# A decoder layer on eight cores: cross-attention scores in 32 by 32 tiles of masked keys, and copies moved to ScalarE

## The chip, the cores and the metric

The kernel runs on the 8 cores of one Trainium2 chip. Each core takes 4 of the 32 sequences and has all the weights, so the cores share nothing but the memory. The metric is the device time of the slowest core in microseconds (us); lower is better.

## What is computed

One layer, in float32, over 32 sequences of 128 rows with 256 features and 16 heads of 16 features:

```python
x = layernorm(x + self_attn(x))            # RMS-normed q, k; y minus its part along v; w_proj
x = layernorm(x + cross_attn(x, ctx))      # Wq, Wk, Wv with biases; blocks of 8 rows
x = layernorm(x + ffn(x))                  # silu(x @ w_gate.T) * (x @ w_up.T) @ w_down.T, int weights
# cross_attn: query row i sees only the 8 context rows of its own block of 8, per head:
scores = einsum('bhnqd,bhnkd->bhnqk', q, k) / sqrt(16)      # n: 16 blocks in 128 rows
out = einsum('bhnqk,bhnkd->bhnqd', softmax(scores), v)
```

## The kernel before

A core treats its four sequences as four row tiles t = 0 to 3 of 128 rows; P is 128, D is 256, C is 2 (halves of the features). Every engine runs a list of steps that is written out by hand at the end of its block: a step such as `cross_max(t)` waits on semaphores, issues its instructions and signals. An engine takes its steps strictly in the order of its list, so a step that waits holds all that stand behind it. SP (SyncE) issues every DMA, in one list too, into one queue.

The stages, with the engines and lines of the kernel before:

- **Self-attention.** On PE `qk(t)` (L859), `vv(p)` for pairs of tiles, `turn_qk(t)` (L884, transposes of the normalised queries and keys), `scores(t)` (L896), `weighted_values(t, half)` (L923), `turn_yt` (L932), `turn_y` (L938), `proj`. VectorE (DVE) sums squares (L576), refines the root (L593 to L598), normalises (`normalise`, L606), copies the queries out of PSUM with a parity mask (`query_feat`, L619), and takes the value's direction out of y (`remove_value`, six instructions from L635 on). ScalarE (ACT) squares, takes roots and exponentials and makes the other PSUM copies.
- **Cross-attention keys and values.** `key(p)` on PE makes keys for two tiles; ACT's `key_out(p)` (L369) adds the key bias and copies them to `k_t_in`. SP's `spread_keys` (L235) then copies them with 8 DMAs into `k_heads`, which GpSimd (POOL) has zeroed with one memset (L552): head by head, 16 partitions of its own, zeros elsewhere. `value(p)` makes values, DVE's `value_out` (L744) adds the value bias, SP's `store_values` (L240) and `spread_values` (L251) carry them through memory into `v_heads`.
- **Cross-attention proper.** `turn_x1` (L956), `query` (PE), `query_out` (DVE, L753, adds the query bias), `cross_scores` (PE), `cross_max` (DVE, L684 the maximum and L688 the difference), `cross_exp` (ACT), `turn_weights` (L1021), `weights_out` (ACT), `cross_values` (L1032), `residual2` (DVE, from L697 on), `norm2`, `turn_x2`.
- **FFN.** `gate_up(u, m)` and `down(u, m)` for two halves u of the rows and six groups m of hidden units; ACT turns the integer weights to float (`weights_float`, L377) and does `gate` and `hidden_top`, DVE does `hidden` (L720), `hidden_rest` (L727) and at the end `residual3` (L733) and `norm3` (L660).

`cross_scores(t)` works on groups g of 32 rows (four blocks of 8). Four matmuls (L1007, bf16) first put -1e30 where a row and a key are of different blocks, 512 columns each. Eight float32 matmuls (L1013) then add the scores: 32 query columns are the weights, all 128 partitions of `k_heads` stream through, 256 columns each. All sixteen heads of a tile stand in the one PSUM bank `X_BANK[t]`.

The functions that the change touches:

Of the kernel before, what the change touches and what calls it, by code (L numbers as in the profile page):

```python
# [14 lines left out]
ALU = mybir.AluOpType  # L15
# [3 lines left out]
P = 128  # L19
# [17 lines left out]
NQ = H // QUAD  # L37
XW = DH + 1
# [8 lines left out]
REFINE = 3  # L47
YSTEPS = 5
# [5 lines left out]
T_BANK = ((1, 3), (6, 6), (4, 4), (5, 5))  # L54
S_BANK = 0
Y_BANK = (6, 4, 5, 6)
X_BANK = (7, 0, 1, 2)
# [3 lines left out]
X2_BANK = (3, 4, 7, 0)  # L61
GU_BANKS = (5, 6)
DOWN_BANK = (3, 4, 1, 2)


def decoder_layer(nc, x_feat, x_rows, ctx_feat, w_qkv, w_proj, w_q, w_kv, b_q, b_kv, w_gate, w_up, w_down, out):
# [23 lines left out]
    with ctx:  # L90
# [7 lines left out]
        bias_qk = place("bias_qk", [P, 2, C], F32)  # L98
        bias_v = place("bias_v", [P, D], F32)
# [4 lines left out]
        off_block = place("off_block", [P, NG, GB, BLK], BF16)  # L104
# [33 lines left out]
        k_t_in = place("k_t_in", [P, C, NT, P], F32)  # L138
        k_heads = place("k_heads", [P, C, NT, HC, P], F32)
# [35 lines left out]
        def flat(ap):  # L175
            return ap.rearrange("p c t -> p (c t)")

# [10 lines left out]
        def _(sp):  # L188
# [40 lines left out]
            def spread_keys():  # L229

                sp.wait_ge(sem("k_t_out"), C * PAIRS)
                sp.wait_ge(sem("k_zero"), 1)
                for h in range(HC):
                    rows = slice(DH * h, DH * (h + 1))
                    sp.dma_start(k_heads[rows, :, :, h, :], k_t_in[rows, :, :, :]).then_inc(sem("k_heads"), 16)  # L235

# [34 lines left out]
            load_rows(0)  # L271
            load_ffn(1)
            load_wxq()
            load_rows(1)
            load_rows(2)
            load_ctx(2)
            load_rows(3)
            load_ctx(3)
            load_ffn(2)
            load_wproj()  # L280
            spread_keys()
            store_values(0)
            store_values(1)
            spread_values(0)
            spread_values(1)
            spread_values(2)
# [6 lines left out]
        def _(act):  # L293
# [32 lines left out]
            def key_feat(t):  # L326

                act.wait_ge(sem("qk_turned"), t + 1)
                if t >= 2:
                    act.wait_ge(sem("scores_done"), t - 1)  # L330
                act.activation(flat(k_f[:, t % 2, :, :]), ps[:, T_BANK[t][1], D:2 * D], ACT.Copy).then_inc(sem("k_out"), 1)

# [30 lines left out]

            def key_out(p):

                act.wait_ge(sem("bias"), 48)
                act.wait_ge(sem("k_t_done"), p + 1)
                for c in range(C):
# [840 lines left out]
```

## Time and profile before

| | us |
|---|---|
| median of 3 runs (lowest to highest) | 86.1 (86.01 to 86.22) |
| the profiled execution, its own time | 86.48 |
| its span on the slowest core, from the first to the last instruction | 84.7 |
| spans of all eight cores | 83.8 to 84.7 |

The profile is of the slowest core of one execution. Busy PE means that a matmul is somewhere in the array: back to back matmuls overlap, so the length of a step is best read from its start to the start of the step behind it. A DMA's landing time runs from its issue to the completion of its last byte. The rows that matter stand below the change.

### The profile page before, as it was taken

To read this page: it belongs to the slowest core of one execution; us is meant where nothing else is said; L and a number is where in the kernel's file an instruction comes from. 1 tells how busy PE (TensorE), PEld (TensorE's weight loads), DVE (VectorE), ACT (ScalarE), POOL (GpSimd) and SP (SyncE) were. 2 spreads that over 40 slices of the span, in tenths; PEclk is the share of its full clock that TensorE was granted. 3 is DMA by queue.
4 is the path that set the end of the run, shared out by engine and by line. 5 is a ranking of instruction groups with operands and counts; after the bars stand their busy time and mean duration, and the time that the engine had idled before them with its cause. 6 is when DMAs were issued, how large, how long until landed. Compare 5 with 4: busy or idle time off the path is not lost.

```text
span 84.7 us, 1976 instructions; the slowest of 8 cores (83.8 to 84.7 us)
## 1 busy us (share of the span) xinstructions
PE 74.7 (88%) x739; PEld 55.0 (65%) x739; DVE 61.7 (73%) x155; ACT 43.4 (51%) x85; POOL 22.2 (26%) x53
## 2 busy tenths in 40 slices
PE   2999999999999999999999859977999999999300
PEld 1224478366768787787694448626889999999200
DVE  2980353946696477699998978899979977886870
ACT  6000427359949295943401349978975563575000
POOL 5999930050000002203303212130033100430160
PEclk9999999999999999999999999999999999999965
DMA  0979987999686000045641557400000000000113
GB/s 19 189 165 267 311 84 123 333 307 318 201 258 213 7 0 8 0 100 104 192 130 21 49 61 80 63 1 0 0 8 0 0 0 0 0 8 4 62 48 137
DMA packets 8426, 8.20 MB, mean 97 GB/s; under 512 B 3424, under 2 KB 7392, under 8 KB 8416
## 3 DMA queue, kind: packets, MB, share of 16 engines
q1 hardware_dynamic: 8416, 8.07, 39.0%
q8 instruction: 6, 0.10, 0.6%
q14 instruction: 4, 0.03, 0.2%
HBM read 6.46 MB, written 1.08 MB: 89 GB/s over the span
## 4 chain that ended last, share of the span: by engine, by line
PE 48%; DMA 18%; SPq 17%; DVE 8%; ACT 3%; issue 2%; POOLq 1%; POOL 0%; ACTq 0%
PE ps L848 23%; DMA bias_qk<-in_b_kv 10%; PE ps L1074 7%; SPq L235 6%; DMA v_scratch<-v_tok 4%; PE ps L896 4%; PE ps L923 4%; DMA v_heads<-v_scratch 4%; SPq L251 3%; SPq L190 2%; PE ps L859 2%; PE ps L1032 2%; ACT k_t_in L369 2%; DVE x_max L684 2%; DVE x_exp L688 2%
## 5 line engine op out<-in xcount | busy, mean ns | idle before, releaser
L507 POOL TENSOR_SCALAR ve<-mv 128x1 f32<-128x1 f32 x12 | 2.7, 227 | 35.2 <-DVE mv L655 35.0
L518 POOL TENSOR_TENSOR v_unit<-v_one,v_inv 128x256 f32<-128x256 f32 x4 | 2.4, 620 | 22.5 <-DVE y_tok L648 16.4
L340 ACT ACTIVATE e<-ps 128x1024 f32<-128x1024 f32 x8 | 7.8, 1028 | 1.0 <-PE ps L896 1.0
L859 PE MATMUL ps<-wqkv,x_in 128*128 128x512 f32 x16 | 7.5, 599 | 0.0
L509 POOL TENSOR_TENSOR rstd<-ve,minus_half 128x1 f32<-128x1 f32 x12 | 7.0, 582 | 1.0
L404 ACT ACTIVATE silu<-ps 128x256 f32<-128x256 f32 x12 | 4.6, 385 | 4.5 <-PE ps L848 4.4
L552 POOL MEMSET k_heads<- 128x8192 f32 x1 | 6.9, 6927 | 0.0
L1084 PE MATMUL ps<-warm 128*128 128x512 f16 x11 | 5.5, 648 | 1.5 <-DVE warm L757 1.5
L848 PE MATMUL ps<-x_hi,wgate 128*128 128x256 f32 x24 | 6.7, 301 | 0.1
L1074 PE MATMUL ps<-wdown,hid_hi 128*128 128x256 f32 x24 | 6.2, 294 | 0.0
L848 PE MATMUL ps<-x_lo,wup 128*128 128x256 f32 x24 | 6.2, 283 | 0.0
L419 ACT ACTIVATE hid_hi<-hidden_f 128x256 fp32r<-128x256 f32 x12 | 5.0, 416 | 2.4 <-DVE hidden_f L720 2.4
L848 PE MATMUL ps<-x_lo,wgate 128*128 128x256 f32 x24 | 6.2, 281 | 0.0
L848 PE MATMUL ps<-x_hi,wup 128*128 128x256 f32 x24 | 6.2, 280 | 0.0
L576 DVE TENSOR_REDUCE sums<-squares 128x32 f32<-128x512 f32 x4 | 2.7, 681 | 4.6 <-ACT squares L299 4.6
L720 DVE SCALAR_TENSOR_TENSOR hidden_f<-ps,silu 128x256 f32<-128x256 f32 x12 | 5.0, 417 | 1.5 <-ACT silu L404 1.2
L1074 PE MATMUL ps<-wdown,hid_lo 128*128 128x256 f32 x24 | 6.0, 282 | 0.0
L299 ACT ACTIVATE squares<-ps 128x512 f32<-128x512 f32 x4 | 2.4, 597 | 6.7 <-PE ps L859 6.7
L727 DVE TENSOR_TENSOR hid_lo<-hidden_f,hid_hi 128x256 fp32r<-128x256 f32 x12 | 4.9, 418 | 0.9 <-ACT hid_hi L419 0.9
L653 DVE BATCH_NORM_STATS2 st<-x_tok 128x6 f32<-128x256 f32 x12 | 5.1, 428 | 0.4
L859 PEld LDWEIGHTS ps<-wqkv,x_in 128*128 128x128 f32 x16 | 3.0, 190 | 3.4 <-issue 3.4
L660 DVE TENSOR_SCALAR x_tok<-x_tok,mv,rstd 128x256 f32<-128x256 f32 x12 | 4.5, 407 | 0.5 <-POOL rstd L509 0.4
(100 smaller groups left out, 186.3 us busy)
## 6 DMA issues: line engine op xcount, KB each, us to landing
wqkv<-in_w_qkv SPq DMA_DIRECT2D x3, 256.0 KB, 5.3
raw<-in_w_gate SPq DMA_DIRECT2D x1, 768.0 KB, 10.1
raw<-in_w_up SPq DMA_DIRECT2D x1, 768.0 KB, 12.0
raw<-in_w_down SPq DMA_DIRECT2D x1, 768.0 KB, 5.4
v_scratch<-v_tok SPq DMA_DIRECT2D x2, 272.0 KB, 3.4
v_heads<-v_scratch SPq DMA_DIRECT2D x16, 34.0 KB, 2.8
x_in<-in_x_feat SPq DMA_DIRECT2D x4, 128.0 KB, 6.0
ctx_in<-in_ctx_feat SPq DMA_DIRECT2D x4, 128.0 KB, 6.9
```

The costliest lines, as they stand in the source:

```text
L235: sp.dma_start(k_heads[rows, :, :, h, :], k_t_in[rows, :, :, :]).then_inc(sem("k_heads"), 16)
L340: act.activation(e32[:, t % 2, half, :], ps[:, b:b + 2, :].rearrange("p b n -> p (b n)"), ACT.Exp, scale=SCORE_SCALE / 4).then_inc(sem("ex ...
L419: act.activation(hid_hi[:, m, :, :].rearrange("p t k -> p (t k)"), hidden_f[:, k % 2, :], ACT.Copy)\
L509: pool.tensor_tensor(rstd[n - 1][:, t:t + 1], ve[n - 1][:, t:t + 1], minus_half[:, :], ALU.pow)\
L552: pool.memset(k_heads[:, :, :, :, :], 0.0).then_inc(sem("k_zero"), 1)
L653: dve.bn_stats(st[n - 1][:, t, :], src).then_inc(sem(f"st{n}"), 1)
L720: dve.scalar_tensor_tensor(hidden_f[:, k % 2, :], ps[:, GU_BANKS[k % 2], 2 * P:4 * P], DEQUANT * DEQUANT, silu[:, k % 2, :], ALU.mult, ALU ...
L727: dve.tensor_tensor(hid_lo[:, m, :, :].rearrange("p t k -> p (t k)"), hidden_f[:, k % 2, :], f32(hid_hi[:, m, :, :]).rearrange("p t k -> p ...
L848: i = pe.matmul(dst, lhs, rhs, start=n == 0, stop=n == len(parts) - 1)
L859: i = pe.matmul(ps[:, QK_BANK[t], :], x_in[:, t, c, :], wqkv[:, c, 0:2 * D], start=c == 0, stop=c == C - 1)
L1074: i = pe.matmul(ps[:, DOWN_BANK[2 * u + t], 0:D], part[:, m, t, :], wdown[:, m, :], start=m == 0 and part is hid_hi, stop=m == M - 1 and p ...
L1084: pe.matmul(ps[:, WARM_BANK, 0:WARM_COLS].rearrange("p (n s) -> p n s", s=2), warm[:, WARM_COLS // 2 - P // 2:WARM_COLS // 2 + P // 2], turns,
```

## The change

- **Scores.** The keys are no longer spread by DMA. `key_out(p)` on ACT writes them twice into `k_m`, once times each column of `parity` (1 and 0 by turns of 16 partitions), so that in each strip of 32 partitions one copy holds the even head and one the odd. `cross_scores(t)` now runs 32 by 32 tiles, a strip s of 32 partitions and a group g of 32 rows each: 16 mask matmuls of 128 columns and 32 score matmuls of 64 columns, into four banks (one for each strip) that all four t share. The memset of `k_heads` and the 8 DMAs are gone.
- **Copies.** `query_feat`, `value_out` and `query_out` go from DVE to ACT. The value bias is added later: `add_value_bias(t)` on POOL adds it to the residual rows. A new DVE step `key_bias` makes the masked key biases.
- **Residual.** `residual2(t)` does its reciprocal and its product in two halves each.
- **Order.** All lists are written anew. The biases are loaded ahead of tiles 2 and 3 of x, the four PSUM banks of several steps change.

```diff
 # SP
             load_wxkv()
+            load_bias()
             load_x(2)
+            load_wproj()
+            load_rows(0)
             load_x(3)
-            load_bias()
...
-            spread_keys()
 # ACT
             def key_out(p):
-                act.wait_ge(sem("bias"), 48)
                 act.wait_ge(sem("k_t_done"), p + 1)
+                if p == 0:
+                    act.wait_ge(sem("bias_km"), 2)
                 for c in range(C):
-                    act.activation(k_t_in[:, c, 2 * p:2 * p + 2, :].rearrange("p t k -> p (t k)"),
-                                   ps[:, KEY_BANK[p], 2 * c * P:2 * (c + 1) * P], ACT.Identity, bias=bias_qk[:, 1, c:c + 1])\
+                    for n in range(2):
+                        act.activation(k_m[:, c, n, 2 * p:2 * p + 2, :].rearrange("p t k -> p (t k)"),
+                                       ps[:, KEY_BANK[p], 2 * c * P:2 * (c + 1) * P], ACT.Identity,
+                                       bias=bias_km[:, n, c:c + 1], scale=parity[:, n:n + 1]).then_inc(sem("k_t_out"), 1)
 # POOL
-            pool.memset(k_heads[:, :, :, :, :], 0.0).then_inc(sem("k_zero"), 1)
+            def add_value_bias(t):
...
+                pool.tensor_tensor(x1_tok[:, t, :], x1_tok[:, t, :], bias_v[:, :], ALU.add).then_inc(sem("x1_biased"), 1)
 # DVE
+            def key_bias():
+                dve.wait_ge(sem("parity"), 10)
+                dve.wait_ge(sem("bias"), BIASES)
+                for n in range(2):
+                    dve.tensor_scalar(bias_km[:, n, :], bias_qk[:, 1, :], parity[:, n:n + 1], None, ALU.mult)
 # PE, cross_scores(t)
+                else:
+                    pe.wait_ge(sem("x_less_max"), t)
                 for g in range(NG):
-                    pe.matmul(ps[G * g:G * (g + 1), X_BANK[t], :], off_block[:, g, :, :].rearrange("b n k -> b (n k)"),
+                    for s in range(STRIPS):
+                        rows = slice(VW * s, VW * (s + 1))
+                        pe.matmul(ps[G * g:G * (g + 1), XS_BANK + s, 0:QUAD * G],
...
                 for c in range(C):
                     for g in range(NG):
-                        rows = slice(G * g, G * (g + 1))
-                        i = pe.matmul(ps[rows, X_BANK[t], c * D:(c + 1) * D], xq[:, t % 2, c, rows],
-                                      k_heads[:, c, t, :, rows], start=False, stop=c == C - 1)
+                        toks = slice(G * g, G * (g + 1))
+                        for s in range(STRIPS):
+                            rows = slice(VW * s, VW * (s + 1))
+                            i = pe.matmul(ps[toks, XS_BANK + s, 2 * c * G:2 * (c + 1) * G], xq[rows, t % 2, c, toks],
+                                          k_m[rows, c, :, t, toks], start=False, stop=c == C - 1)
```

How the lists change, at the places that the prediction speaks of. SP's list before, from the cross-attention weights on (`x_in` are tiles of x, `raw` the FFN weights, `x_tok` here the residual rows):

```order
L213 DMA wxkv<-in_w_kv 128x1024
L190 DMA x_in<-in_x_feat 128x256 x2
L207 DMA bias_v<-in_b_kv 128x256
L209 DMA bias_qk<-in_b_q 128x2x1
L209 DMA bias_qk<-in_b_kv 128x2x1
L226 DMA raw_119<-in_w_gate 128x1536
```

And with the change:

```order
L220 DMA wxkv<-in_w_kv 128x1024
L214 DMA bias_v<-in_b_kv 128x256
L216 DMA bias_qk<-in_b_q 128x2x1
L216 DMA bias_qk<-in_b_kv 128x2x1
L197 DMA x_in<-in_x_feat 128x256
L223 DMA wproj<-in_w_proj 128x512
L201 DMA x_tok<-in_x_rows 128x256
L197 DMA x_in<-in_x_feat 128x256
```

The three bias loads moved ahead of tiles 2 and 3 of x. DVE's list at the start of the self-attention, with the change (L631 sums the squares of a tile, L648 to L653 refine, L661 normalises, L787 is `key_bias`):

```order
L631 TENSOR_REDUCE sums<-squares 128x32
L648 TENSOR_TENSOR rs_sq<-rs_82 128x32
L650 SCALAR_TENSOR_TENSOR rs_u<-sums,rs_sq 128x32
L653 SCALAR_TENSOR_TENSOR rs<-rs_u,rs_82 128x32
L631 TENSOR_REDUCE sums<-squares 128x32
L661 TENSOR_TENSOR qk_n<-ps,rs 128x512
L787 TENSOR_SCALAR bias_km<-bias_qk,parity 128x2 x2
L648 TENSOR_TENSOR rs_sq<-rs_82 128x32
```

Before, tile 0 was normalised right behind its refinement; now the sum of tile 1 stands between them, and behind the normalisation a step that waits for the biases. DVE's list where the cross-attention passes into the FFN, with the change (L724 and L729 are `cross_max`, L738 begins `residual2`, L764 is `hidden`, L755 `x2_rest`):

```order
L724 TENSOR_REDUCE x_max<-ps 128x16
L729 TENSOR_TENSOR x_exp<-ps,x_max 128x4x4x32
L700 TENSOR_SCALAR x_tok<-x_tok,mv_94,rstd_100 128x256
L755 TENSOR_TENSOR x_lo<-ps,x_hi 128x2x128 x2
L738 RECIPROCAL x_inv<-ps 128x8 x2
...
L764 SCALAR_TENSOR_TENSOR hidden_f<-ps,silu 128x256
L738 RECIPROCAL x_inv<-ps 128x8 x2
...
L764 SCALAR_TENSOR_TENSOR hidden_f<-ps,silu 128x256
```

Here `residual2(3)` moved from behind to ahead of `hidden(0, 1)`, and the four `query_out` that stood among these steps are gone.

## Rows read from the trace of the kernel before

**Rows 1.** The page's part 1: busy us, share of the span, instructions.

```profile
PE 74.7 (88%) x739; PEld 55.0 (65%) x739; DVE 61.7 (73%) x155; ACT 43.4 (51%) x85; POOL 22.2 (26%) x53
```

**Rows 2.** Timeline of PE, middle: start, length, engine, line, instructions, [idle before, releaser].

```profile
40.77 0.60 PE L932 MATMUL ps<-identf,yt 128*128 128x128 f32 x4
...
44.32 0.40 PE L1007 MATMUL ps<-own_block,off_block 128*32 128x512 bf16 x4
...
49.70 0.68 PE L1032 MATMUL ps<-v_heads,p_t 128*32 128x68 f32 x32 [1.25 <-DMA v_heads<-v_scratch]
...
63.76 0.28 PE L848 MATMUL ps<-x_hi,wgate 128*128 128x256 f32 x1
...
78.88 0.27 PE L1074 MATMUL ps<-wdown,hid_lo 128*128 128x256 f32 x1
```

**Rows 3.** Timeline of PE near the start.

```profile
12.26 0.63 PE L884 MATMUL ps<-identf,qk_n 128*128 128x128 f32 x4
12.73 1.89 PE L848 MATMUL ps<-ctx_in,wxkv 128*128 128x256 f32 x8
14.46 1.88 PE L859 MATMUL ps<-wqkv,x_in 128*128 128x512 f32 x4
16.17 0.60 PE L884 MATMUL ps<-identf,qk_n 128*128 128x128 f32 x4
17.10 1.99 PE L848 MATMUL ps<-wqkv,x_in 128*128 128x256 f32 x8 [0.33 <-ACT k_t_in L369]
```

**Rows 4.** DMA issues of SP: columns as in the page's part 6, us to landing last.

```profile
bias_qk<-in_b_kv SPq DMA_DIRECT2D x1, 1.0 KB, 8.5
```

**Rows 5.** Timeline of SP: issues, start and length.

```profile
4.92 1.23 SPq L190 DMA_DIRECT2D x_in<-in_x_feat  x2
...
7.70 0.47 SPq L209 DMA_DIRECT2D bias_qk<-in_b_kv  x1
```

**Rows 6.** A window of 1 us: busy us of five engines, PE clock, DMA share, GB/s.

```profile
12.00:13.00 1.00, 0.92 (x7) 0.74 (x7) 0.12 (x1) 0.78 (x2) 0.00 (x0) 1.00 0.79 32
```

**Rows 7.** Timeline of DVE near the start: the first sum and the first normalisation.

```profile
9.41 0.69 DVE L576 TENSOR_REDUCE sums<-squares 128x32 f32<-128x512 f32 x1 [3.41 <-ACT squares L299]
...
11.43 0.69 DVE L606 TENSOR_TENSOR qk_n<-ps,rs 128x512 f32<-128x512 f32 x1
```

**Rows 8.** Instructions of L1007, L1013 and L1032: ns min/median/max, first and last start.

```profile
L1007 PE MATMUL ps<-own_block,off_block x16: 389/390/390, 44.3 to 55.3; 128*32 128x512 bf16 x16
L1013 PE MATMUL ps<-k_heads,xq x64: 379/379/379, 44.5 to 56.2; 128*32 128x256 f32 x64
L1032 PE MATMUL ps<-v_heads,p_t x128: 220/221/247, 49.7 to 62.5; 128*32 128x68 f32 x128
```

**Rows 9.** Timeline of PE: one `cross_scores`, its score part.

```profile
46.80 1.04 PE L1013 MATMUL ps<-k_heads,xq 128*32 128x256 f32 x16
```

**Rows 10.** Timeline of DVE in the cross-attention.

```profile
41.48 0.42 DVE L635 TENSOR_TENSOR y_tmp<-ps,v_unit 128x256 f32<-128x256 f32 x1
...
50.44 0.26 DVE L697 RECIPROCAL x_inv<-ps 128x16 f32<-128x16 f32 x1 [0.40 <-PE ps L1032]
...
52.11 0.18 DVE L655 BATCH_NORM_AGGREGATE mv<-st 128x2 f32<-128x6 f32 x1
...
62.61 0.42 DVE L720 SCALAR_TENSOR_TENSOR hidden_f<-ps,silu 128x256 f32<-128x256 f32 x1
```

**Rows 11.** One window of DVE: length, busy us (instructions), clock, DMA share, GB/s.

```profile
41.48:63.03 21.55, 19.06 (x50) 1.00 0.31 50
```

**Rows 12.** Timeline of DVE at the end.

```profile
78.96 0.42 DVE L733 TENSOR_TENSOR x_tok<-ps,x_tok 128x256 f32<-128x256 f32 x1 [0.27 <-PE ps L1074]
```

**Rows 13.** Timeline of ACT: a copy without and one pair with a bias.

```profile
16.21 0.84 ACT L369 ACTIVATE k_t_in<-ps,bias_qk 128x256 f32<-128x256 f32 x2 [1.57 <-DMA bias_qk<-in_b_kv]
...
26.78 0.39 ACT L331 ACTIVATE k_f<-ps 128x256 f32<-128x256 f32 x1
```

**Rows 14.** One window of ACT, columns as in rows 11.

```profile
17.50:33.00 15.50, 10.71 (x19) 1.00 0.52 168
```

More of the change, by code:

```diff
@@ L98, in decoder_layer @@
         bias_qk = place("bias_qk", [P, 2, C], F32)
+        bias_km = place("bias_km", [P, 2, C], F32)
         bias_v = place("bias_v", [P, D], F32)
@@ L782, in _ @@
             residual1(1)
-            value_out(1)
             norm1(0)
             norm1(1)
+            residual1(2)
             remove_value(3)
-            query_out(0)
-            residual1(2)
-            query_out(1)
+            norm1(2)
             cross_max(0)
@@ L792, in _ @@
             cross_max(1)
-            norm1(2)
             norm1(3)
             residual2(0)
-            query_out(2)
-            residual2(1)
-            query_out(3)
             cross_max(2)
             norm2(0)
+            residual2(1)
+            cross_max(3)
             norm2(1)
-            cross_max(3)
             x2_rest(0)
@@ L806, in _ @@
             hidden(0, 0)
+            residual2(3)
+            hidden(0, 1)
             hidden_rest(0, 0)
-            hidden(0, 1)
-            residual2(3)
             hidden(0, 2)
+            norm2(2)
+            norm2(3)
             hidden_rest(0, 1)
             hidden(0, 3)
-            norm2(2)
-            norm2(3)
             hidden_rest(0, 2)
-            hidden_rest(0, 3)
             hidden(0, 4)
@@ L836, in _ @@
             hidden_rest(1, 5)
-            norm3(0)
+            residual3(1)
             residual3(2)
@@ L1091, in _ @@
             qk(2)
+            scores(0)
             turn_qk(1)
             vv(1)
-            scores(0)
             qk(3)
-            value(0)
-            scores(1)
+            turn_qk(2)
             weighted_values(0, 0)
             weighted_values(0, 1)
-            turn_qk(2)
-            key(1)
-            turn_qk(3)
-            scores(2)
+            scores(1)
+            value(0)
             turn_yt(0)
             weighted_values(1, 0)
+            turn_qk(3)
             weighted_values(1, 1)
+            scores(2)
+            key(1)
+            turn_yt(1)
+            turn_y(0)
             weighted_values(2, 0)
             weighted_values(2, 1)
-            turn_yt(1)
-            turn_y(0)
             scores(3)
@@ L1125, in _ @@
             query(1)
+            cross_scores(0)
             turn_y(3)
-            cross_scores(0)
+            turn_x1(2)
             proj(3)
```

328 lines of the change are left out of this document (169 added, 159 removed).

## The prediction

> **What bounds the kernel now.** First the busy shares: PE is busy for 88% of the span, VectorE (DVE) for 73%, ScalarE (ACT) for 51% [rows 1]. The reader is to see that PE's list is the first suspect and that DVE has little slack. Then PE's timeline: from its warm-up to its last matmul at 78.88 us it stops for only a few waits, the longest 1.25 us at 49.70, where `cross_values(0)` waits for the values' DMA [rows 2]; a shorter one, 0.33 at 17.10, goes back to the key bias, whose DMA lands 8.5 after its issue at 7.70, at 16.2 [rows 3, 4, 5]. So a step added or delayed on PE ahead of 41 us is paid in full. Between 41.5 and 63.0 it is less plain: DVE is busy for 19.06 of 21.55 there [rows 11], as long as PE, and its last result, `hidden(0, 1)` at 62.61 to 63.03 [rows 10], is what `gate_up(0, 3)` on PE needs, which starts at 63.76 [rows 2]. Here both engines bound. Behind it the FFN is PE's alone, and the tail is DVE's and the store's.
>
> I take the change by these three stretches, each against the profiled execution (86.48 us, 0.38 above the median of 86.1), and give the result against the median: a difference in one is a difference in the other.
>
> **The start, ahead of 41 us: +0.7.** Two edits delay PE here. `normalise(0)` started at 11.43; now the sum of tile 1 stands ahead of it, 0.69 long [rows 7], some 0.6 from start to start. So it ends near 12.65 where it ended at 12.1, and `turn_qk(0)` starts at 12.7, not 12.26; `key(0)` takes its 1.73 (12.73 to 14.46) [rows 3] and PE is ready for `qk(2)` near 14.9. It must have tile 2 of x, and that load now stands behind the biases. What do these cost the queue? In 12 to 13 us, when they pass, the DMA engines are 79% busy and move 32 GB/s [rows 6]: tiny and repeated packets, which hold all that stands behind them. Two tiles (256 KB) less ahead of them let them pass some 0.9 earlier, so the last bias lands near 15.3 and tile 2, next in the queue, near 15.6. Then `qk(2)` starts at 15.6 for 14.46: 1.14 later. The other side: `turn_qk(1)` at 16.17 is 0.47 long by the step of the same kind at 12.26, and PE then had nothing until 17.10, a hole of 0.46 [rows 3]; `scores(0)`, which moves up to this place, fills it. Net +0.7. Bounds: if the biases pass no sooner than before, another 0.9 is lost; if tile 2 is there in time, only the 0.45 of the late normalisation counts against that hole, and nothing is lost. I take the middle value, as the load's order in the queue is certain. `key_bias`, which blocks DVE until the bias lands, ends near 15.6; `normalise(1)` follows by 17.0 and PE wants it at 18.4. It costs nothing.
>
> Does ACT keep up? From 17.5 to 33 it was busy for 10.71 of 15.5 [rows 14]. Into this stretch come three `query_feat` (two instructions each, 0.4 to 0.47 long by the copies without and with a per-partition operand [rows 13], so 0.75 a step with their overlap, 2.25), one `value_out` (0.5), and one weight conversion (1.4, moved from later): 14.9 of 15.5. So ACT is nearly full but does not decide; the price is zero as long as no step there is 0.6 longer in all. The copies with two per-partition operands in `key_out` have no row; 0.47 with one is the nearest. The Trainium skill (ScalarE: Activation LUTs, What ACT_TABLE_LOAD costs) gives about 93 ns for each such operand, which agrees with 0.47 against 0.39 here; by it the eight pieces of `key_out` would cost 0.8 more in all, and the sum would stay as it is.
>
> **The middle, 41 to 63 us: from +0.7 to -0.6.** What the scores cost first. Before, four mask matmuls of 390 ns pass in 0.40 [rows 2, 8], so matmuls in different tiles start a few ns apart; sixteen of 379 ns take 1.04, four to a tile [rows 9, 8]; a step of both is 1.2. Now 80 instructions go to 16 tiles, five each. From below: the 32 matmuls of `cross_values` take 0.68, each 221 ns, eight to a tile [rows 2, 8], so one tile gives (0.68 - 0.22) / 7 = 66 ns a matmul; five are 0.33, and with the first's 0.22 a step is 0.55. From above: count those 32 as one stream, 15 ns each, and 80 take 1.4. I take 0.7, near the lower end, as the rows show independent tiles. That frees 0.5 on PE in each of four steps, but it is not the gain itself, since DVE has the longer list.
>
> DVE's list: `proj(2)` ends where `turn_yt(3)` starts, 40.77 [rows 2], with the lag 41.5, and `residual1(2)` opens the stretch. To the 19.06 busy us of before [rows 11] (they include that step, 1.0) the change does this. Out: four `query_out` of 0.42, 0.38 each with overlap, -1.5; `hidden_rest(0, 0)`, which now follows, -0.4. In: `residual2(3)`, 1.85 by the one at 50.44 to 52.29 [rows 10], less 0.1 overlap, +1.75; the halves of four `residual2`, two small instructions more each, 0.2 a step (half of the 0.26 of a reciprocal of 16 columns is fixed at least), +0.8. That is 19.7. The idle part was 2.49. The query's and value's waits in it go; what stays are hand-overs and the loop through PE and ACT between `norm2(1)` and `x2_rest(1)`: 1.7 by my count. 41.5 + 19.7 + 1.7 = 62.9, with a little for the wait on `proj(3)` 63.1. `gate_up(0, 3)` starts at 63.15, not 63.76: -0.6, with `residual2(3)` already done.
>
> The 1.25 on the DMA goes: with the spread keys' eight issues out of SP's list, `store_values(0)` waits only for `value_out(0)` near 28 and `v_heads` of tile 0 is there long before 48. The key spread itself held nobody. What is late next is DVE, as counted. POOL's `add_value_bias` has no price: POOL is busy for 26% [rows 1] and adds tiles 0 to 2 before `residual2(0)` comes to its addition.
>
> **FFN and tail: -0.2.** The same matmuls stand behind 63.76 in both. Before they take 15.4 to the last end (78.88 + 0.27) [rows 2], some 0.7 of it waits on `hidden` and `hid_lo`; with DVE rid of `residual2(3)` I count 0.3 back. At the end `residual3(1)`, 1.0, moves behind the last `hidden_rest`, and PE has one `down` more to cover it: `residual3(2)`, at 78.96 before [rows 12], comes 0.1 later against PE's end.
>
> **Sum:** -0.6 - 0.3 + 0.1 = -0.8; 86.1 - 0.8 = **85.3 us**. A measurement here tells about 0.2% (0.17 us) from no change.
>
> **Rivals.**
> 1. *The small tiles come out one after another* (slower). If 80 instructions pass at 15 ns or slower, a step is 1.4. The first, ahead of `cross_max(0)`, is paid with 0.6, and as the four steps now share four banks and each waits for `x_less_max` of the one before, DVE and PE take turns: about 0.3 more in each of the other three. +1.5, so 86.8. It decides from about 1.1 a step, where the gain is gone. For it: no row has 32 by 32 tiles. Against: rows 8 and 9. The Trainium skill (TensorE: Matmul & The Clock Gate, Back-to-back issue gap) says that starts are never closer than about 25 ns however short the matmul; by that a step would be 2.2 and the kernel, estimated from it, near 89. The trace speaks against it across tiles: 32 in 0.68 is 15 ns [rows 2].
> 2. *Tile 2 of x comes as late as the bias came* (+0.9: 86.2, hardly a change). For it: the bias packets, not the bytes ahead, may set the time.
> 3. *The start costs nothing* and the cover holds (-0.7: 84.6). For it: only the slowest of 16 DMA engines holds tile 2.
> 4. *The change does nothing where it matters*: the spread keys gated nobody, and if the idle 2.49 of DVE stays, the middle gives 0.8 back: 86.1.
>
> **Chances.** Forecast 0.55, with its own range of 84.4 to 86.0; rival 1 0.13, 0.02 of it the 25 ns; rival 2 0.12; rival 3 0.12; rival 4 0.08. Faster: 0.55 and 0.12 less a tail, 0.65. Same: 0.11, from rivals 4 and 2. Slower: 0.24. The range reaches from rival 3's spread to rival 1: 84.0 to 86.9.
>
> **What would show it.** Right: `qk(2)` near 15.6 behind a wait on a DMA; a `cross_scores` step of 0.5 to 0.9 on PE; `query_out` gone from DVE and `hidden(0, 1)` ending near 63; no DMA wait ahead of `cross_values(0)`; the last matmul near 78.2. Wrong: a score step over 1.1, PE waiting on ACT between 20 and 40, or a wait over 1 us inside the FFN.

## The result: slower by 2.8%

The changed kernel takes 88.56 us (median of four, 88.23 to 88.83), the kernel before 86.1: a ratio of 1.0284 [1.0249 to 1.0319], 2.46 us slower, outside the range. The profiled execution took 88.23, with a span of 86.4 on the slowest core. When e13 to e16 ran, TensorE's granted clock fell to 0.81 for 8 to 15 us, between 12 and 38 us of their traces, and the kernel before took 88.50 beside them, so their ratios stand for that clock alone.

The page of after, busy shares and the queue that brings PE its program:

```profile
PE 74.2 (86%) x979; PEld 56.2 (65%) x979; DVE 58.8 (68%) x155; ACT 51.2 (59%) x107; POOL 18.8 (22%) x62
...
q8 instruction: 8, 0.13, 0.7%
```

DVE has indeed less to do (68% for 73%, [rows 1]), and PE is busy for the same 74 us, with 240 matmuls more. Neither is busy for longer than before; the 2 us are idle time. PE's timeline in the start, after:

```profile
12.73 0.63 PE L909 MATMUL ps<-identf,qk_n 128*128 128x128 f32 x4 [0.54 <-DVE qk_n L661]
...
14.92 1.88 PE L884 MATMUL ps<-wqkv,x_in 128*128 128x512 f32 x4
...
40.09 1.13 PE L873 MATMUL ps<-wproj,yf 128*128 128x256 f32 x4
```

`turn_qk(0)` stands at 12.73 as forecast, but `qk(2)` follows at 14.92, with no wait on tile 2 of x; on this core the step at 15.6 was not there. Against [rows 3] that is 0.46 later. PE's timeline in the middle, after:

```profile
44.00 0.28 PE L1034 MATMUL ps<-own_block,off_block 32*32 32x128 bf16 x16
44.07 0.91 PE L1043 MATMUL ps<-k_m,xq 32*32 32x64 f32 x64
...
47.01 0.27 PE L1034 MATMUL ps<-own_block,off_block 32*32 32x128 bf16 x16
47.08 0.49 PE L1043 MATMUL ps<-k_m,xq 32*32 32x64 f32 x21
48.57 0.67 PE L1043 MATMUL ps<-k_m,xq 32*32 32x64 f32 x43 [1.00 <-issue]
...
52.34 0.66 PE L1043 MATMUL ps<-k_m,xq 32*32 32x64 f32 x40 [0.22 <-issue]
...
56.38 0.66 PE L1051 MATMUL ps<-identf,x_exp 128*128 128x128 f32 x4 [0.77 <-ACT x_exp L413]
...
59.79 0.44 PE L1070 MATMUL ps<-identf,x_tok 128*128 128x128 f32 x2 [0.85 <-DVE x_tok L700]
...
65.78 0.39 PE L873 MATMUL ps<-x_hi,wgate 128*128 128x256 f32 x1 [0.71 <-DVE hidden_f L764]
```

The 1.25 on the DMA [rows 2] is gone. A score step takes 0.98 from its first start to its last end where 1.27 was needed before [rows 2, 8, 9], and 1.04 from its start to the start of the step behind it where that was 1.19; the forecast had 0.7 for 1.2. So the tiles free 0.15 to 0.3 a step and not 0.5. In the middle of step 1 stands a new thing: 1.00 in which PE waited for nothing that the profile shows ("issue"). `gate_up(0, 3)`, the last line, starts at 65.78; forecast 63.15, before 63.76. DVE between `residual1(2)` and the end of `hidden(0, 1)`, as a window (columns as in [rows 11]) and in four rows of its timeline:

```profile
41.71:65.72 24.01, 19.60 (x57) 1.00 0.12 15
```

```profile
49.28 0.69 DVE L724 TENSOR_REDUCE x_max<-ps 128x16 f32<-128x512 f32 x1 [1.06 <-PE ps L1043]
...
55.68 0.28 DVE L738 RECIPROCAL x_inv<-ps 128x8 f32<-128x8 f32 x2 [0.71 <-PE ps L1062]
...
63.49 0.27 DVE L738 RECIPROCAL x_inv<-ps 128x8 f32<-128x8 f32 x2
...
65.33 0.39 DVE L764 SCALAR_TENSOR_TENSOR hidden_f<-ps,silu 128x256 f32<-128x256 f32 x1
```

The reader is to see that 19.60 busy us are the 19.7 of the forecast, and that the idle part, 24.01 less 19.60, is 4.41 where the forecast had 1.7. From `gate_up(0, 3)` to PE's last end it takes 15.0 (15.4 before), and the tail 0.1 more, both as forecast.

One core is not the kernel. Over the eight cores `gate_up(0, 3)` starts at 62.66 to 63.76 before and at 64.18 to 65.78 after, and the slowest core of before, whose rows stand ahead of the prediction, had met the bias and the values late. Against a quiet core of before (62.66; quiet is here and below a core on which PE met no late load and kept its clock) the forecast's 63.15 was no gain but a loss of 0.5. The last matmul of `proj(2)`, the last `proj` ahead of the scores, starts at 39.96 on a quiet core before and at 40.61 after.

### The profile page after: what moved, and what is told of

It reads as the page before. It is cut to its first block, busy times and chain, and to the rows that moved or that the text cites. A ratio compares the mean times of both kernels' runs of the same rounds, so it can differ in the third digit from the quotient of the medians.

```text
span 86.4 us, 2483 instructions; the slowest of 8 cores (84.8 to 86.4 us)
## 1 busy us (share of the span) xinstructions
PE 74.2 (86%) x979; PEld 56.2 (65%) x979; DVE 58.8 (68%) x155; ACT 51.2 (59%) x107; POOL 18.8 (22%) x62
## 4 chain that ended last, share of the span: by engine, by line
PE 56%; DVE 18%; DMA 7%; ACT 7%; issue 5%; SPq 1%; POOL 1%; POOLq 1%
PE ps L873 24%; DMA ctx_in<-in_ctx_feat 7%; PE ps L1108 6%; PE ps L884 6%; PE ps L1098 3%; PE ps L1043 3%; DVE st L693 3%; PE ps L1051 3%; PE ps L921 2%; DVE sums L631 1%; ACT L439 1%; PE ps L909 1%; DVE hidden_f L764 1%; PE ps L948 1%; PE ps L957 1%
## 5 line engine op out<-in xcount | busy, mean ns | idle before, releaser
L631 DVE TENSOR_REDUCE sums<-squares 128x32 f32<-128x512 f32 x4 | 2.7, 685 | 6.2 <-ACT squares L297 6.2
L764 DVE SCALAR_TENSOR_TENSOR hidden_f<-ps,silu 128x256 f32<-128x256 f32 x12 | 5.1, 422 | 2.2 <-ACT silu L434 1.6
L700 DVE TENSOR_SCALAR x_tok<-x_tok,mv,rstd 128x256 f32<-128x256 f32 x12 | 5.3, 457 | 1.4 <-POOL rstd L549 1.4
L873 PEld LDWEIGHTS ps<-x_hi,wgate 128*128 128x128 f32 x24 | 4.5, 188 | 1.7 <-DVE hidden_f L764 0.9
L1043 PE MATMUL ps<-k_m,xq 32*32 32x64 f32 x256 | 4.2, 225 | 1.2 <-issue 1.2
```

Source lines behind the costliest of these rows:

```text
L700: return dve.tensor_scalar(x, x, mv[n - 1][:, t, 0:1], rstd[n - 1][:, t:t + 1], ALU.subtract, ALU.mult)
L764: dve.scalar_tensor_tensor(hidden_f[:, k % 2, :], ps[:, GU_BANKS[k % 2], 2 * P:4 * P], DEQUANT * DEQUANT, silu[:, k % 2, :], ALU.mult, ALU ...
L873: i = pe.matmul(dst, lhs, rhs, start=n == 0, stop=n == len(parts) - 1)
L1043: i = pe.matmul(ps[toks, XS_BANK + s, 2 * c * G:2 * (c + 1) * G], xq[rows, t % 2, c, toks], k_m[rows, c, :, t, toks], start=False, stop=c ...
```

## Experiments

Ratios are to the kernel before on the same chip, with 95% intervals.

### The hole inside a score step: e1, e2, e5, e6, e9

e1 cuts each warm-up matmul into four, which moves all of PE's program by 33 matmuls:

```diff
-                pe.matmul(ps[:, WARM_BANK, 0:WARM_COLS]..., turns, ...)
+                for part in range(4):
+                    cols = slice(part * WARM_COLS // 8, (part + 1) * WARM_COLS // 8)
+                    pe.matmul(ps[:, WARM_BANK, 0:WARM_COLS]...[:, cols, :], ..., turns[:, cols, :], ...)
```

> The changed kernel with one edit: each of the 11 warm-up matmuls of 512 columns is cut into four of 128, so that 33 more matmuls (and weight loads) stand in PE's program ahead of everything, and nothing else differs. Theory A, that the hole inside cross_scores(1) (1.00 us on the slowest core, 0.45 to 1.00 on five of eight) is PE waiting for its next piece of program: 16 KB of program are some 127 matmuls with their loads, the holes in steps 1 and 2 lie 127 matmuls apart, and the piece's DMA lands 1.3 to 1.5 us before PE goes on. Then the seam moves from the 38th matmul of step 1 to about the 5th, the seam ahead of it from the start of step 0 to about 39.8 us, where PE runs slowly, and both holes go; the slowest core falls to what the cores without a hole take, 85.1 of 86.4, and the time to about 87.3 (ratio to the kernel before about 1.015). Rival B, that the hole belongs to the 32 by 32 tiles or their four banks: it stays behind the 37th matmul of step 1, and the time stays near 88.5 (1.028).

88.34 us, 1.0257 [1.0212 to 1.0302]. PE's timeline of its slowest core, step 1:

```profile
47.56 0.23 PE L1034 MATMUL ps<-own_block,off_block 32*32 32x128 bf16 x4
48.58 0.27 PE L1034 MATMUL ps<-own_block,off_block 32*32 32x128 bf16 x12 [0.78 <-issue]
48.62 0.89 PE L1043 MATMUL ps<-k_m,xq 32*32 32x64 f32 x64
```

The hole moved by exactly 33 matmuls, from behind the 37th to behind the 4th. So it sits at a place of the program and not at a tile or a bank: PE waits for program. But it did not go: on four cores the piece started at 40.3 to 42.9 and there is no hole, on the other four at 45.1 to 46.3, and there is. The packets of queue 8 in the trace of after fit, core by core (us):

```
core   piece starts  took  landed   hole in step 1, until
0      44.99         1.79  46.78    0.73, 48.08
1      46.31         0.90  47.21    1.00, 48.65
3      44.85         1.28  46.13    0.18, 47.53
4      44.83         1.97  46.80    0.73, 48.08
5      44.76         1.69  46.45    0.45, 47.79
6      45.22         1.82  47.05    1.00, 48.57
2, 7   44.69-44.76   0.92-1.09  45.68-45.78  none
```

PE goes on 1.3 to 1.5 after the piece of 16 KB has landed. A piece is some 127 matmuls with their loads, as that many lie between the places in steps 1 and 2: 43 of step 1, 44 of `turn_weights`, `query` and `cross_values`, 40 of step 2. On core 6 the 127 ahead of the place in step 1 ran from 43.69 to 47.57, in 3.9 us, where the 127 ahead of those had taken 11.3; there PE ran dry. Even on the cores without a listed hole (1, 3, 5, 7) the place in step 2 costs something: that step is 1.19 long on them, and 1.46 with the hole of 0.22 on cores 0, 2, 4 and 6. Why a piece starts when it does no run shows.

e2 writes a step's masks with four matmuls (row strips of 128 columns) in place of sixteen:

```diff
-                for g in range(NG):
-                    for s in range(STRIPS):
-                        pe.matmul(ps[G * g:G * (g + 1), XS_BANK + s, 0:QUAD * G], off_block[rows, :, :]..., own_block..., ...)
+                for s in range(STRIPS):
+                    pe.matmul(ps[:, XS_BANK + s, 0:QUAD * G], off_block[rows, :, :, :]..., own_block..., ...)
```

> The changed kernel with the masks of a step written by four matmuls of 32 rows by 128 columns instead of sixteen of 32 by 32: 68 matmuls a step, 48 fewer in all. Theory A (program fetch): the seam in step 1 moves from the 38th matmul to about the 62nd of 68, PE comes there only 0.2 later, so the hole is some 0.2 shorter and the hole of step 2 goes with its seam to query(3); a step costs 0.05 to 0.1 less; time about 88.0 (ratio 1.022). Theory C, that the tiles' own throughput (0.9 a step for 80 matmuls, 11 ns each) is the loss: a step falls to 0.77 and the time by about 0.5, to 88.0, with the hole unchanged. Told apart by where the hole lies and by the length of a step.

88.56, 1.0303 [1.0278 to 1.0329]: nothing gained. The hole stood behind the 49th matmul of step 1, 0.58 to 0.98 long on three cores and 0.13 to 0.16 on four more; the 62nd was my miscount, as only step 0's twelve lie ahead of step 1, and 37 + 12 is 49. A step without a hole was 1.02 long to its last end, no shorter than the 0.97 to 0.98 with sixteen masks, so theory C's 0.77 failed too.

e5 moves the spread of the later values:

```diff
+            sp.wait_ge(sem("x_scored"), 1)
             spread_values(2)
             spread_values(3)
```

> The changed kernel with one wait more on SP: the spread of the values of tiles 2 and 3 (eight DMAs, issued from 41.3 to 44.9 in the changed kernel) waits until cross_scores(0) is done, about 45.0, so it is issued from 45.2 to 48.8; cross_values(2) wants tile 2 at 55 or later. Theory H, that PE's piece of program comes late because the spread's packets of 272 B hold up the DMA engine that carries it (it starts at 44.7 to 46.3 and takes 0.9 to 2.0, and a core has a hole in cross_scores(1) where it lands after 46.4): the piece starts by 44.7 on all cores and takes 0.9 to 1.0, no core has a hole over 0.2, gate_up(0, 3) on the slowest core starts at 64.5 in place of 65.78, and the time falls by 0.8 to 1.3, to about 87.5 (ratio to the kernel before 1.016). Rival I, that the piece is asked for too late and the traffic has no part in it: holes stay on several cores, 88.5 (1.028).

88.74, 1.0332 [1.0289 to 1.0375]. The holes of step 1 shrank to 0.18 to 0.38 on three cores and under 0.1 on five, and in their place step 2 got one of 0.77 or 1.04 on every core. The next piece started at 49.5 to 50.2 on seven cores (48.2 to 49.7 before the edit); that it came late because it now shared the DMA engines with the spread is argued and not shown. Theory H holds for how long a piece takes, not for when it starts (44.6 to 45.6 with no spread about), and moving the traffic only moved the hole.

e6 leaves out the score matmuls of half of the heads; e9 leaves out the same and cuts those that are left in two:

```diff
-                for c in range(C):
+                for c in range(1):
...
-                            i = pe.matmul(ps[toks, XS_BANK + s, 2 * c * G:2 * (c + 1) * G], xq[rows, t % 2, c, toks], k_m[rows, c, :, t, toks], ...)
+                            for n in range(2):
+                                i = pe.matmul(ps[toks, XS_BANK + s, n * G:(n + 1) * G], xq[rows, t % 2, c, toks], k_m[rows, c, n, t, toks], ...)
```

> The changed kernel with the score matmuls of the second half of the heads left out (those heads get the mask alone): 48 matmuls a step in place of 80, 128 fewer in all, everything else as it was. It prices all that the number of tiles costs, throughput and program fetch together. Theory A (program fetch) with the tiles' throughput: a step takes 0.55 in place of 0.9 to 1.0, no hole, and the slowest core is some 1.2 + 0.5 earlier at gate_up(0, 3): time about 87.0 (ratio 1.011). Theory J, that the idle time of DVE at its hand-overs with PE and ACT (4.41 us of 24.0 between residual1(2) and hidden(0, 1), where I had counted 1.7) is mostly the order and not the tiles: of the 4.41 only the 1.06 of the hole goes, gate_up(0, 3) still starts after 64.0 on every core where the kernel before had 62.7 to 63.8, and the kernel stays slower than the one before, at or above 87.0.

> The run with half of the heads' scores left out (86.56), but each of the score matmuls that are left, 64 columns, is cut into two of 32: again 80 matmuls a step and the program as long as the changed kernel's, with the arithmetic of the half. Theory A1, that the program's length and the count of matmuls are the price: a step goes from about 0.6 back to 0.9, the hole in cross_scores(1) comes back on several cores, and the time to 88.0 to 88.6 (ratio 1.023 to 1.030). Theory A2, that what the tiles compute is the price (columns or work per tile): it stays within 0.3 of 86.6 (1.003 to 1.010).

e6: 86.56, 1.0058 [1.0039 to 1.0077]; e9: 88.75, 1.0286 [1.0237 to 1.0334]. First e6 on core 2 (PE's step 0 and `gate_up(0, 3)`, then DVE's window), then e9, step 1 of its slowest core:

```profile
43.84 0.59 PE L1043 MATMUL ps<-k_m,xq 32*32 32x64 f32 x32
...
63.19 0.39 PE L873 MATMUL ps<-x_hi,wgate 128*128 128x256 f32 x1 [0.60 <-DVE hidden_f L764]
```

```profile
41.48:63.14 21.66, 19.55 (x57) 1.00 0.12 16
```

```profile
47.13 0.47 PE L1044 MATMUL ps<-k_m,xq 32*32 32x32 f32 x21
48.82 0.66 PE L1044 MATMUL ps<-k_m,xq 32*32 32x32 f32 x43 [1.23 <-issue]
```

The same arithmetic in twice the matmuls costs 2.0 us (0.0228 of 86.1), and the holes are back at their old place. For these score matmuls the count sets the price and not the columns: 64 of 64 columns take 0.91, 64 of 32 columns 0.90, 32 of 64 columns 0.59, so some 11 ns from start to start behind the first's 0.21. The Trainium skill (TensorE: Matmul & The Clock Gate, Back-to-back issue gap) has a floor of about 25 ns; across 16 tiles the rows are below it. On this core, the earliest of the eight in e6 (63.19 to 64.09), DVE's list ends at 63.14 and `gate_up(0, 3)` starts at 63.19: the forecast's 63.1 and 63.15. Yet the time is 86.56 and not 85.3, as quiet cores of before already start it at 62.66.

All cores of e6 together say more. This is DVE's idle time between `residual1(2)` and `hidden(0, 1)` beside the length of a score step to its last end; the last three rows are runs told below:

```
lists    run     score step      DVE idle
new      e6      0.66            2.09-2.11, all cores
new      after   0.97            3.25-3.34, cores 2, 3 and 7 (no hole in step 1, or 0.18)
new      after   0.97 + holes    3.71-4.49, the other five (4.41 on core 6)
new      e8      1.26            4.09, quiet cores
old      e11     0.97            2.56-2.59, all cores
old      e10     1.26            2.74-2.76, all cores
```

With the new lists each 0.3 of a step costs DVE 0.8 to 1.2 of waiting, which is the 0.3 of three or four of the four steps: a tile's score step is waited for. In the old order the same 0.3 changes the idle time by 0.2. Of the 4.41 some 1.1 is the holes, 1.2 the longer step, and 2.1 stays, where 1.7 had been counted. Theory J fails by its own words: more than the hole goes, `gate_up(0, 3)` starts after 64.0 on one core only, and 86.56 is under 87.0.

### The order on ACT and DVE: e3, e4

```diff
             cross_exp(0)
+            weights_float(1)
...
             cross_exp(1)
+            weights_float(2)
...
-            weights_float(1)
             cross_exp(2)
```

and for e4 besides

```diff
-            residual2(3)
             hidden(0, 1)
+            residual2(3)
```

> The changed kernel with two weight conversions moved on ACT only: weights_float(1) right behind cross_exp(0), weights_float(2) right behind cross_exp(1), both into stretches where ACT waited for PE (2.58 and 1.50 us). Theory D, that ACT's order costs the time in the middle: cross_exp(2) starts near 54.65 in place of 55.71, the wait of 0.77 ahead of turn_weights(2) goes, half of it comes through (DVE's residual2(1) ends at 57.6, cross_max(3) started at 57.99), time about 88.1 (ratio 1.023). Rival E, that DVE's list and the hole set the middle: nothing, 88.5 (1.028).

> As the run before, and on DVE hidden(0, 1) ahead of residual2(3). Theory F, that residual2(3) ahead of hidden(0, 1) is what delays the FFN: gate_up(0, 3) loses its wait of 0.71 on hidden_f and starts about 1.1 earlier than in the changed kernel, time about 87.4 (ratio 1.015). Rival G, that the FFN gives it back: residual2(3) ends 0.4 later, norm2(3) and x2_rest(3) follow it, and gate_up(1, 0) or a down step waits as long instead: the same as the run before.

Both slower: 89.81, 1.0421 [1.0399 to 1.0443], and 90.45, 1.0513 [1.0452 to 1.0573]. In e3 the wait of 0.77 ahead of `turn_weights(2)` went as expected, and `turn_x2(1)` waited the longer for DVE, 1.37 for 0.85. Then this happened on three cores of eight (core 3: PE's row, then windows with columns as in [rows 6]):

```profile
59.66 0.44 PE L1070 MATMUL ps<-identf,x_tok 128*128 128x128 f32 x2 [1.37 <-DVE x_tok L700]
```

```profile
60.00:61.00 1.00, 0.53 (x5) 0.29 (x3) 0.45 (x2) 0.81 (x2) 0.00 (x0) 1.00 0.00 0
61.00:62.00 1.00, 0.97 (x5) 0.97 (x6) 0.93 (x5) 0.98 (x2) 0.00 (x0) 0.60 0.00 0
62.00:63.00 1.00, 1.00 (x9) 0.78 (x12) 0.75 (x3) 0.47 (x1) 0.09 (x1) 0.50 0.00 0
63.00:64.00 1.00, 1.00 (x33) 0.82 (x33) 0.42 (x1) 0.38 (x1) 0.69 (x2) 0.50 0.06 16
```

Behind PE's waits ahead of 61, the 1.37 of this row the longest, the granted clock fell to 0.5 (1.2 GHz) for some 3 us; such cores came out at 86.5 to 87.7 where the others had 85.4 to 86.2. The wait alone does not decide it: four of the five cores that kept 1.00 had waited 1.31 to 1.38 at the same place. In e4 four cores lost the clock, three of them behind a wait of 1.14 to 1.15. Why these cores and not the others stays open. In e4 `gate_up(0, 3)` came 0.9 earlier on cores that kept the clock, and PE waited 1.48 in front of `gate_up(0, 4)` instead: rival G.

### POOL beside DVE: e7

```diff
-            add_value_bias(0)
-            add_value_bias(1)
...
-                dve.wait_ge(sem("x1_biased"), t + 1)
+                dve.wait_ge(sem("x1_done"), t + 1)
```

> The changed kernel without POOL's four additions of the value bias (the output lacks that bias). Theory K, that POOL's additions slow DVE's work on SBUF beside them (norm1(3) took 0.76 beside one, 0.41 otherwise): norm1(3) takes 0.41, DVE's busy time in the middle falls by 0.3 to 0.4, and the time by up to 0.4, to 88.1 (ratio 1.024). Rival L, that DVE waits right behind it anyway: norm1(3) is short and residual2(0) waits the longer for cross_values(0): 88.5 (1.028).

88.63, 1.0295 [1.0256 to 1.0334]: rival L. After (POOL, then DVE's `norm1(3)`), and e7's `norm1(3)` with the wait behind it:

```profile
49.13 2.10 POOL L567 TENSOR_TENSOR x_tok<-x_tok,bias_v 128x256 f32<-128x256 f32 x3
```

```profile
50.62 0.76 DVE L700 TENSOR_SCALAR x_tok<-x_tok,mv,rstd 128x256 f32<-128x256 f32 x1
```

```profile
49.24 0.40 DVE L696 TENSOR_SCALAR x_tok<-x_tok,mv,rstd 128x256 f32<-128x256 f32 x1
...
49.94 0.28 DVE L734 RECIPROCAL x_inv<-ps 128x8 f32<-128x8 f32 x2 [0.30 <-PE ps L1058]
```

Beside POOL's additions the normalisation takes 0.76, without them 0.40; DVE then waits 0.30 for PE, and the time is the same. The Trainium skill (SBUF — State Buffer, SBUF: two separate sides) says that of such a pair the one that starts first holds the shared port for its whole instruction, and the other is blocked. The trace agrees: the addition beside it ran from 50.50 to 51.22, and the normalisation, begun at 50.62, ended 0.15 behind it; on core 2 of the same execution, where it began at 49.21 in an addition that ended at 49.62, it took 0.57 and again ended 0.16 behind. The lists are the new ones here; what POOL's additions cost in the old order was not run.

### Scores, lists and start apart: e8, e10 to e18

e8 puts the old scores into the changed kernel (spread keys in `k_heads`, four masks of 512 columns and 16 matmuls of 128 rows a step, a bank for each step). With them go `key_bias` and the halves of `residual2`, which is in one piece again; the copies on ACT, the loads and the lists stay:

```diff
-            spread_values(1)
+            spread_values(1)
+            spread_keys()
...
-                for g in range(NG):
-                    for s in range(STRIPS): ...
+                    i = pe.matmul(ps[rows, XS_BANK + t, c * D:(c + 1) * D], xq[:, t % 2, c, rows], k_heads[:, c, t, :, rows], ...)
```

> The changed kernel with the scores alone as they were before: keys spread by eight DMAs (behind the spread of the values of tiles 0 and 1), four masks of 512 columns and 16 matmuls of 128 rows a step, each step in a bank of its own, values in their old order and residual2 in one piece; the copies on ACT, the value bias on POOL, the loads' order and the lists of the engines stay as changed. 240 matmuls fewer, q8 back from eight packets to six. Theory A (the number of tile matmuls is the loss, by program fetch and by a step that is no shorter than the old one): no hole on any core, a step about 1.2, time 86.0 to 86.8 (ratio 1.000 to 1.009), well under 88.5. Theory M (the new lists, the copies on ACT and the POOL additions are the loss, whatever makes the scores): 88 or more (1.023).

88.84, 1.0279 [1.0229 to 1.0329]. No core had a hole and q8 was back at six packets, and it was no faster. Its quiet cores ended at 85.3 to 85.8, half a microsecond behind the changed kernel's cores without a hole (84.8 to 85.1), and two cores fell to a clock of 0.5 at 61 to 63, as above. Theory A alone does not hold: the new lists lose with the old step of 1.26 as they do with the tiles' 0.97 and its holes. With e6's step of 0.66 they lose only 0.5, start included.

e10 and e11 take PE's list from `query(1)`, ACT's from `x1_feat(0)` and DVE's from `residual1(2)` on in the old order, e10 with the old scores, e11 with the tiles; e12 adds to e11 the four masks and a `residual2` in one piece:

```diff
-            query(2)
-            cross_values(0)
-            cross_scores(2)
+            cross_values(0)
+            turn_x1(2)
...
-            residual2(3)
-            hidden(0, 1)
+            hidden(0, 1)
+            residual2(3)
```

> The run with the old scores (88.84), and the lists of PE, ACT and DVE from query(1), x1_feat(0) and residual1(2) on in their old order: cross_scores(2) and (3) side by side, residual2(3) behind hidden(0, 1), the old order of the FFN. The query's copies stay on ACT and the value bias on POOL. The run before gave gate_up(0, 3) at 64.6 on cores without any hole, 2.0 later than the kernel before (62.7), and the FFN gave only 0.3 of it back. Theory M1, that the new order of the lists is that loss: gate_up(0, 3) at 61.9 to 63 (DVE's list has four query_out, 1.5, less than the kernel before), time 85.2 to 86.2 (ratio 0.988 to 1.000). Theory M2, that the copies on ACT, POOL's additions or the loads' order are the loss: 87.5 or more (1.015).

> The changed kernel, tiles included, with the same old lists; only cross_scores(2) goes ahead of query(3), as the four shared banks hold cross_scores(3) until DVE has read step 2. Theory M1 with A (the order and the tiles' program each cost): 1.0 to 2.0 faster than the changed kernel, 86.5 to 87.5 (ratio 1.006 to 1.017), and slower than the run with the old scores in the same lists by the holes and by the wait of cross_scores(3). If the tiles cost nothing apart from the order: the same as that run or faster, 85 to 86.

> The run before with the masks of a step in four matmuls (48 matmuls fewer) and the weighed values written by PE in the heads' order, so that residual2 needs one reciprocal and one product (0.08 less each of four times). Theory A: fewer or shorter holes, 0.3 to 0.8 faster than the run before. If the holes are not on its path: 0.3 at most.

87.65, 1.0163 [1.009 to 1.0236]; 87.59, 1.0159 [1.0125 to 1.0193]; 87.45, 1.0165 [1.0127 to 1.0203]. The order of the lists costs 1.0 to 1.1 (ratios from 1.0284 to 1.0159 with the tiles, from 1.0279 to 1.0163 with the old scores, of 86.1); with the wide interval of e10 the second is 1.0, give or take 0.8. In the old order the form of the scores costs nothing: PE has no hole there, and gets nothing for the shorter step, as the shared banks make it wait for DVE (0.45 and 1.11). e12's four masks and whole `residual2` gain nothing either. All three still lose 1.4. DVE from `residual1(2)` to `hidden(0, 1)`, e10 on core 6 and the kernel before on core 0, both quiet:

```profile
43.80:62.66 18.86, 16.11 (x40) 1.00 0.13 17
```

```profile
43.40:61.94 18.54, 16.57 (x43) 1.00 0.27 32
```

In the same order DVE has 0.46 less to do and takes 0.32 longer: its idle time is 2.75 where it was 1.97. And two rows of PE in e10, on core 2:

```profile
15.73 0.70 PE L875 MATMUL ps<-wqkv,x_in 128*128 128x512 f32 x1 [0.65 <-DMA x_in<-in_x_feat]
...
31.08 1.10 PE L864 MATMUL ps<-ctx_in,wxkv 128*128 128x256 f32 x4 [0.51 <-DMA ctx_in<-in_ctx_feat]
```

Here is the late tile 2, and a tile 3 of the context that the forecast did not name; in nearly every execution with the changed loads one to four cores of eight have one of these waits, 0.2 to 0.8 long, and the slowest core sets the time. e13 and e14 (e11 and e10) undo this, e15 the loads alone in the changed kernel, e16 adds e12's edits; e17 and e18 are e13 and e14 again:

```diff
             load_wxkv()
-            load_bias()
             load_x(2)
+            load_bias()
...
             load_ctx(2)
+            load_ctx(3)
             load_rows(1)
             load_ffn(0)
...
-            sum_squares(1)
             normalise(0)
+            sum_squares(1)
```

> The tiles in the old lists (87.59), and two edits at the start undone: DVE's normalise(0) ahead of sum_squares(1), and on SP tile 2 of x ahead of the biases and tile 3 of the context ahead of the FFN's weights. In the profiles so far the last proj ahead of the scores starts at 40.61 on a core that nothing disturbs, 39.96 in the kernel before, and one to three cores of eight wait besides 0.2 to 0.8 for tile 2 of x (at 15.1) or 0.2 to 0.8 for tile 3 of the context (at 29.7 to 30.7). Theory N, that what is left of the loss (1.5) is the start, its fixed 0.65 and these waits on the slowest core: the wait of 0.54 ahead of turn_qk(0) and both DMA waits go, proj(2) starts near 40.0 on all cores, time 86.2 to 86.7 (ratio 1.001 to 1.008). Theory O, that it is not (the scores' and ACT's part of the middle): 87.2 or more.

> The old scores in the old lists (87.65) with the same two edits at the start. Theory N: 86.0 to 86.6 (ratio 0.999 to 1.006); all that is then left of the change is the query's and values' copies on ACT and the value bias on POOL. Theory O: 87.2 or more.

> The changed kernel with SP's order alone edited: tile 2 of x ahead of the biases, tile 3 of the context ahead of the FFN's weights. The two DMA waits on single cores go, the fixed 0.65 of the start, the holes and the lists stay. If the waits are on the slowest core in most executions: 0.3 to 0.6 faster than the changed kernel, 88.0 (ratio 1.022). If the cores with a hole set the time anyway: within 0.2 of 88.5.

> All repairs together: tiles with four masks a step, the weighed values in the heads' order, the old lists, the start's two edits. Theory N: 86.0 to 86.5 (ratio 0.999 to 1.005), as good as the kernel before and hardly better, as the middle is set by the same hand-overs between PE, ACT and DVE. If DVE's shorter list counted after all: 85.3 or less (0.991).

e13 1.0026 [1.0004 to 1.0048], e14 1.0035 [1.0019 to 1.0052], e15 no usable ratio (89.75 beside 88.50, inconclusive), e16 1.0032 [1.0007 to 1.0057].

> The tiles in the old lists with the start's two edits once more: in the last comparison TensorE's granted clock was 0.81 from 17 to 33 us in all kernels, the one before included (88.5 in place of 86.1), so that PE itself was slower there than the start's other engines and hid what they cost. At the full clock, theory N: proj(2) near 40.0 on all cores, no wait on a DMA at 15.1 or 29.7, time 86.2 to 86.7 (ratio 1.001 to 1.008). Theory O: 87.2 or more (1.013).

> The old scores in the old lists with the start's two edits, for the same reason once more. Theory N: 86.0 to 86.6 (ratio 0.999 to 1.006). Theory O: 87.2 or more (1.013).

e17 86.39, 1.0058 [1.0034 to 1.0082], and e18 86.24, 1.0031 [1.0015 to 1.0048]. e17, PE on core 4:

```profile
14.45 1.88 PE L884 MATMUL ps<-wqkv,x_in 128*128 128x512 f32 x4
...
39.39 1.13 PE L873 MATMUL ps<-wproj,yf 128*128 128x256 f32 x4
...
46.37 0.28 PE L1034 MATMUL ps<-own_block,off_block 32*32 32x128 bf16 x16 [0.45 <-DVE x_exp L729]
...
55.27 0.28 PE L1034 MATMUL ps<-own_block,off_block 32*32 32x128 bf16 x16 [1.12 <-DVE x_exp L729]
```

`qk(2)` is back at 14.45, no core waits for tile 2 of x or for the context, and all eight spans lie within 84.2 to 84.6. Theory N holds: the start costs 0.9 (ratios from 1.0159 to 1.0058) to 1.1 (from 1.0163 to 1.0031). What is left, 0.3 to 0.5, has two traces: on the earliest cores `proj(2)` starts 0.13 (e18) and 0.19 (e17) later than on the quiet core before (39.33 and 39.39 for 39.20), and `norm1(2)` and `norm1(3)`, beside POOL's additions, take 1.31 (e18) and 1.14 (e17) for their normalisations where they took 0.73. No run took either away.

No version beat the kernel before.

## Why the prediction was wrong

By its own steps. When the order and then the start are undone (after, e11, e17), the loss falls into three parts: order of the lists 1.1 (1.0284 to 1.0159), start 0.9 (1.0159 to 1.0058), the rest 0.5 (1.0058). Each part carries the intervals of its two ratios, some 0.4. These prices hold along this path and do not add up in general: in e6 the new order, the changed start and the rest cost 0.5 together, once the step is 0.66.

- **The middle, from +0.7 to -0.6: the step that failed.** DVE's list was taken as the bound ("DVE has the longer list"), the end was formed from its busy sum and an idle 1.7 "by my count", and PE's score step was given no price up to about 1.1. The idle was 4.41 on the slowest core. In the new lists DVE waits for the score steps: with 0.66 the idle is 2.1, with 0.97 it is 3.3, and the holes make 4.41 of it. The bound is the loop in which PE, ACT and DVE hand each tile on. e10 shows the same without tiles or holes: less work on DVE there, and longer waits.
- **DVE's busy sum, 19.7 for 19.60, is right by luck.** The halves of `residual2` were put at 0.2 a step and cost 0.08 (1.93 for 1.85); POOL's additions were put at nothing and cost 0.35 in `norm1(3)`. The two errors cancel.
- **The score step, 0.7 for 0.98 to its end and 1.04 to the next step.** The bounds (0.55 and 1.4) held it; I took the lower end's neighbourhood, while PE gives out a score matmul every 11 ns or so though they go to 16 tiles, nearer to rival 1. The program fetch was in no bound: holes in step 1 of 0.18 to 1.00 on six of eight cores. Rival 1 had the sign and half of the mechanism, at 86.8.
- **`residual2(3)` ahead of `hidden(0, 1)`.** Put into DVE's list at +1.75 and given back at 0.3 in the FFN; the FFN did give back 0.4, but only undoing the whole order (e11) gives the 1.0 back; undoing this one edit, on top of e3's, moves the wait into the FFN (e4).
- **The start, +0.7.** On a quiet core it is +0.65, which is luck, as it comes by another way: `normalise(0)` alone delays PE, 0.46 at `qk(2)`, which does not wait for tile 2, and 0.2 more is lost behind it, where the forecast had 1.14 less a filled hole. The wait on tile 2 comes on single cores (rival 2), one on the context that no step of the forecast has beside it, and since the slowest of eight counts, undoing it all is worth 0.9 to 1.1. One core's profile was taken for the eight.
- **ACT does not decide ahead of 41, no DMA wait ahead of `cross_values(0)`, FFN -0.3, tail +0.1:** as forecast. The bias landed at 14.2, not 15.3.

Still open: why a piece of PE's program starts at 40.3 on one core and at 46.3 on another in e1; which move in the order of the lists costs the 1.0; why some cores lose the clock in e3, e4 and e8; and what the last 0.3 to 0.5 of e17 and e18 are.

## What to carry to other kernels

Where three engines hand tiles to one another, the end of a stretch does not follow from the busiest engine's sum: count each hand-over, and ask what waits when that engine gets shorter. Here the sum was right and the waits were off by 2.7. The score matmuls here were priced by their number, and where 127 matmuls, most of them of this kind, ran in 3.9 us PE ran out of program, which no wait in the profile names. On eight cores read every core's start: a load that is just in time on one is late on another, and the slowest one is the time. And measure a gain from a core that nothing disturbs, or the disturbance is counted as a gain.

## What the hardware showed that was not expected

- PE's program comes in pieces of 16 KB, some 127 matmuls with their loads, each 0.9 to 2.0 us in transfer (after) and usable 1.3 to 1.5 after landing; dense 32 by 32 matmuls used one up before the next was there (holes to 1.00 us in after, 1.23 in e9).
- 32 by 32 matmuls that go to 16 tiles start some 11 ns apart, whether they have 32 or 64 columns (64 in 0.90 and 0.91).
- TensorE's granted clock fell to 0.5 for about 3 us on two to four cores of eight (e8, e3, e4), behind PE's waits in the stretch ahead, while the other cores of the same executions, with waits as long, kept 1.00.
- A DVE normalisation begun during one of POOL's additions ended 0.15 to 0.16 us behind an addition, whenever it had begun, and took 0.48 to 0.90 for 0.40 (six cores of after).
